# Inverse transform of a sequence kernel: fp32 products on unsplit spectra in place of three fp32r products, with its halves placed between the forward halves

## The edit

Each product with a high and a low part in `inverse` becomes one fp32 matmul of the unsplit spectrum `y_f` with the unsplit table `inv_sb`. ScalarE's `y_high` and GpSimd's `low_y` are gone, and VectorE writes its sums straight into `y_f`, of which there are two buffers. The table's high part is loaded on SyncE's queue, and the low part is added to it by an accumulating load issued by GpSimd. TensorE does half a `forward`, then half an `inverse`, for batches 1 and 2 with 0 and 1.

```diff
-        inv_hl = sb("inv_hl", [HALF, MF, 2 * LO], F32R)
-        yc, ys = sb("yc", [HALF, 2, CH]), sb("ys", [HALF, 2, CH])
+        inv_sb = sb("inv_sb", [HALF, MF, LO])
+        y_f = [sb("y_f0", [HALF, MF, CH])]
...
@@ sync
             sp.dma_start(wo_sb[:], wo).then_inc(wo_in, 16)
+            sp.dma_start(inv_sb[:], inv_parts[:, :, 0:LO]).then_inc(inv_high_in, 16)
...
@@ gpsimd
-            def low_y(b, k):
-
-                if b >= 2 and k == 0:
-                    pool.wait_ge(inv_mm, MC * (b - 2) + MC)
-                pool.wait_ge(yhi_done, 2 * b + k + 1)
-                pool.tensor_tensor(y_lo[b % 2][:, 2 * k:2 * k + 2], (yc, ys)[k][:],
-                                   y_hi[b % 2][:, 2 * k:2 * k + 2].bitcast(F32), ALU.subtract).then_inc(ylo_done, 1)
...
-            pool.wait_ge(g_mm, 2)
-            pool.dma_start(inv_hl[:], inv_parts).then_inc(inv_in, 16)
+            pool.wait_ge(inv_high_in, 16)
+            pool.dma_start(inv_sb[:], inv_parts[:, :, LO:2 * LO], accum_op=ALU.add).then_inc(inv_in, 16)
...
@@ tensor
                 if c == 0:
-                    pe.wait_ge(ylo_done, 2 * b + k + 1)
+                    pe.wait_ge((yc_done, ys_done)[k], b + 1)
...
                 for m in (2 * k, 2 * k + 1):
-                    hi, lo = (inv_hl[:, m, LO * p:LO * p + LO] for p in range(2))
-                    yh, yl = y_hi[b % 2][:, m, P * c:P * c + P], y_lo[b % 2][:, m, P * c:P * c + P]
-                    pe.matmul(o, yh, hi, start=m == 0, stop=False, skip_group_check=True)
-                    pe.matmul(o, yh, lo, start=False, stop=False, skip_group_check=True)
-                    mm = pe.matmul(o, yl, hi, start=False, stop=m == MF - 1, skip_group_check=True)
+                    mm = pe.matmul(o, y_f[b % 2][:, m, P * c:P * c + P], inv_sb[:, m], start=m == 0, stop=m == MF - 1,
+                                   skip_group_check=True)
...
-            forward(1)
-            inverse_all(0)
-            forward(2)
-            inverse_all(1)
+            forward(1, (0, 1))
+            inverse_half(0, 0)
+            forward(1, (2, 3))
+            inverse_half(0, 1)
+            forward(2, (0, 1))
+            inverse_half(1, 0)
+            forward(2, (2, 3))
+            inverse_half(1, 1)
             prep_att(0)
...
@@ scalar
-            def y_high(b, k):
-                if b >= 2:
-                    act.wait_ge(inv_mm, MC * (b - 2) + MC)
-                act.wait_ge((yc_done, ys_done)[k], b + 1)
-                act.activation(y_hi[b % 2][:, 2 * k:2 * k + 2], (yc, ys)[k][:], ACT.Copy).then_inc(yhi_done, 1)
...
@@ vector
-                if b >= 1:
-                    dve.wait_ge(ylo_done, 2 * b - 1 + k)
+                if b >= 2 and k == 0:
+                    dve.wait_ge(inv_mm, MC * (b - 2) + MC)
                 dve.wait_ge(even_used, 2 * b + k + 1)
                 dve.wait_ge(odd_used, 2 * b + k + 1)
                 p = 4 * b + 2 * k
-                dve.tensor_tensor((yc, ys)[k][:], pr[p % PR][:], pr[(p + 1) % PR][:], (ALU.subtract, ALU.add)[k]
+                dve.tensor_tensor(y_f[b % 2][:, 2 * k:2 * k + 2], pr[p % PR][:], pr[(p + 1) % PR][:], (ALU.subtract, ALU.add)[k]
                                   ).then_inc((yc_done, ys_done)[k], 1)
```

More of the change, by code:

```diff
@@ L86, in build @@
         raw.close()
-        inv_hl = sb("inv_hl", [HALF, MF, 2 * LO], F32R)
-        yc, ys = sb("yc", [HALF, 2, CH]), sb("ys", [HALF, 2, CH])
         PR = 3
         pr = [sb(f"pr{r}", [HALF, 2, CH]) for r in range(PR)]
-        y_hi = [sb("y_hi0", [HALF, MF, CH], F32R)]
-        y_lo = [sb("y_lo0", [HALF, MF, CH], F32R)]
+        inv_sb = sb("inv_sb", [HALF, MF, LO])
+        y_f = [sb("y_f0", [HALF, MF, CH])]
         first = ExitStack()
@@ L134, in build @@
         first.close()
-        y_hi.append(sb("y_hi1", [HALF, MF, CH], F32R))
-        y_lo.append(sb("y_lo1", [HALF, MF, CH], F32R))
+        y_f.append(sb("y_f1", [HALF, MF, CH]))
+        sb("past_first", [HALF, MF, CH])
         y_sb = sb("y_sb", [P, MC, TOK])
@@ L197, in build @@
         w1_in = [sem(f"w1_in{h}") for h in range(4)]
-        lag_dft_in, fwd_hl_in, inv_in = sem("lag_dft_in"), sem("fwd_hl_in"), sem("inv_in")
+        lag_dft_in, fwd_hl_in, inv_high_in, inv_in = (
+            sem(n) for n in ("lag_dft_in", "fwd_hl_in", "inv_high_in", "inv_in"))
         w2_in = [sem(f"w2_in{h}") for h in range(2)]
@@ L226, in build @@
         yc_done, ys_done = sem("yc_done"), sem("ys_done")
-        yhi_done, ylo_done, inv_mm = sem("yhi_done"), sem("ylo_done"), sem("inv_mm")
+        inv_mm = sem("inv_mm")
         w2_hi_done, w2_lo_done = sem("w2_hi_done"), sem("w2_lo_done")
@@ L403, in _ @@
             pool.tensor_tensor(spec[0:1, 0], spec[0:1, 0], row_sb[:, R_BR:R_BR + CH], ALU.add).then_inc(spec_bias, 1)
-            pool.wait_ge(g_mm, 2)
-            pool.dma_start(inv_hl[:], inv_parts).then_inc(inv_in, 16)
+            pool.wait_ge(inv_high_in, 16)
+            pool.dma_start(inv_sb[:], inv_parts[:, :, LO:2 * LO], accum_op=ALU.add).then_inc(inv_in, 16)
             low_eo(1)
             low_w1(0)
-            low_y(0, 0)
-            low_y(0, 1)
             low_eo(2)
-            low_y(1, 0)
             low_w1(1)
-            low_y(1, 1)
             low_eo(3)
             low_w1(2)
-            low_y(2, 0)
             low_w2(0)
-            low_y(2, 1)
             low_w1(3)
-            low_y(3, 0)
             low_w2(1)
-            low_y(3, 1)
             def add(t, e):
@@ L589, in u_chunk, with forward @@
                               hl1[t][:, 0], hl1[t][:, 1], True, True).then_inc(u_mm, 1)
-            def forward(b):
-                for m in range(MF):
+            def forward(b, ms=range(MF)):
+                for m in ms:
                     f = slice(HALF * m, HALF * m + HALF)
@@ L715, in _, with inverse_half @@
                 u_chunk(k)
[L717 to L720, removed]
-            forward(1)
-            inverse_all(0)
-            forward(2)
-            inverse_all(1)
+            def inverse_half(b, k):
+                for c in range(MC):
+                    inverse(b, k, c)
+            forward(1, (0, 1))
[6 more added lines that the diff above has]
+            inverse_half(1, 1)
             prep_att(0)
@@ L994, in _ @@
             u_silu(2)
-            y_high(0, 0)
             u_silu(3)
@@ L998, in _ @@
             u_silu(5)
-            y_high(0, 1)
             eo_high(2)
@@ L1003, in _ @@
             w1_high(3)
-            y_high(1, 0)
             w1_high(4)
             w1_high(5)
-            y_high(1, 1)
             eo_high(3)
@@ L1011, in _ @@
             w2_high(1)
-            y_high(2, 0)
             w1_high(7)
-            y_high(2, 1)
             prep_sq(0)
             prep_rstd(0)
-            y_high(3, 0)
             w2_high(2)
@@ L1020, in _ @@
             w2_high(3)
-            y_high(3, 1)
             def hidden(j):
```

## The computation

```python
h = tok_ref(x, W, b)                       # (32, 248, 128)
xn = layernorm(h)
u = silu(xn @ Wu.T + bu); v = silu(xn @ Wv.T + bv)          # 384 channels
a = rpe_net(idx)                                            # 2*248 lags
y = rfft(v, m, axis=2) * rfft(a, m, axis=1)[None]
out = irfft(y, m, axis=2)[:, :, :n, :]
h = h + (u * out) @ Wo.T + bo
h = h + experts(layernorm(h))              # 8 experts of 128-512-128, top 2
```

## Where the time went without the edit

| what | value |
|---|---|
| median time | 183.74 us |
| the profiled execution: time, span of its slowest core (core 1) | 183.75 us, 182.0 us |
| spans of the other seven cores | 171.6 to 174.8 us |
| PE / DVE / ACT / POOL busy | 95% / 72% / 69% / 43% |
| granted clock from 50 to 92 us | 1.00 |
| chain that ended last, by engine | PE 78%, DVE 12%, issue 3%, POOL 3%, ACT 2% |
| y_lo on POOL (L397) | 4 records, 7.7 us in the page; 8 instructions are issued |

### Profiler output for the unedited kernel

One profiled execution on the slowest core, in us unless ns is written; L12 is line 12 of the kernel. 1 busy time (PEld: TensorE's weight loads), 2 busy tenths in 40 slices (PEclk: granted clock), 3 DMA queues, 4 the chain that ended last, 5 costly groups with the idle time before them and its releaser, 6 DMA issues.

```text
span 182.0 us, 2540 instructions; the slowest of 8 cores (171.6 to 182.0 us)
## 1 busy us (share of the span) xinstructions
PE 173.1 (95%) x800; PEld 137.4 (75%) x800; DVE 131.9 (72%) x264; ACT 125.7 (69%) x226; POOL 77.7 (43%) x74
## 2 busy tenths in 40 slices
PE   6999999999999698999999999989999999999981
PEld 6433576989899566989888687858888888888871
DVE  6869344468999999857559475596888667667693
ACT  3442343479999873758688487868788888888850
POOL 7309024004576767653008718443312233331293
PEclk9999999999999999999999999999999999999998
DMA  4999720002990438977172000000001850000001
GB/s 72 283 290 270 173 86 3 0 0 42 250 272 4 61 63 140 282 151 115 44 295 113 4 0 0 2 0 0 4 0 29 244 235 0 4 2 0 0 0 56
DMA packets 4703, 16.31 MB, mean 90 GB/s; under 512 B 605, under 2 KB 1117, under 8 KB 4434
## 3 DMA queue, kind: packets, MB, share of 16 engines
q1 hardware_dynamic: 3538, 11.54, 20.9%
q0 software_dynamic: 1152, 4.62, 13.7%
HBM read 15.62 MB, written 0.54 MB: 89 GB/s over the span
## 4 chain that ended last, share of the span: by engine, by line
PE 78%; DVE 12%; issue 3%; POOL 3%; ACT 2%; DVEq 0%; POOLq 0%; ACTq 0%
PE ps L756 7%; PE ps L760 7%; PE ps L757 7%; PE ps L805 7%; PE ps L779 7%; PE ps L778 7%; PE ps L476 3%; PE ps L482 2%; PE ps L489 2%; PE ps L519 2%; PE ps L452 2%; PE ps L625 2%; PE ps L546 2%; PE ps L454 2%; PE ps L453 2%
## 5 line engine op out<-in xcount | busy, mean ns | idle before, releaser
L1430 DVE TENSOR_TENSOR hid_lo<-hid,hid_hi 128x496 fp32r<-128x496 f32 x63 | 47.1, 749 | 25.1 <-ACT hid_hi L1035 24.6
L1029 ACT ACTIVATE hid<-ps,start_sb 128x496 f32<-128x496 f32 x64 | 43.2, 676 | 18.1 <-PE ps L760 16.0
L434 POOL TENSOR_TENSOR h<-h,scaled 128x496 f32<-128x496 f32 x15 | 25.7, 1716 | 57.7 <-DVE scaled L1388 57.7
L1035 ACT ACTIVATE hid_hi<-hid 128x496 fp32r<-128x496 f32 x63 | 38.4, 609 | 0.0
L756 PE MATMUL ps<-hl,w_hi 128*128 128x496 f32 x64 | 26.3, 410 | 0.0
L778 PE MATMUL ps<-hid_hi,w_hi 128*128 128x496 f32 (+1 forms) x68 | 25.5, 375 | 0.0
L779 PE MATMUL ps<-hid_hi,w_lo 128*128 128x496 f32 (+1 forms) x68 | 25.4, 374 | 0.0
L760 PE MATMUL ps<-hl,w_hi 128*128 128x496 f32 x64 | 24.8, 387 | 0.0
L757 PE MATMUL ps<-hl,w_lo 128*128 128x496 f32 x64 | 24.7, 386 | 0.0
L805 PE MATMUL ps<-hid_lo,w_hi 128*128 128x496 f32 x60 | 23.3, 388 | 0.6 <-DVE hid_lo L1430 0.6
L625 PE MATMUL ps<-inv_hl,y_hi 124*128 124x248 f32 x48 | 14.5, 302 | 1.8 <-POOL y_lo L397 1.8
(11 more groups left out here) (207 smaller groups left out, 349.6 us busy)
## 6 DMA issues: line engine op xcount, KB each, us to landing
cb<-comb_dram SPq DMA_DIRECT2D x8, 496.0 KB, 6.6
w_lo<-w POOLq DMA_DIRECT2D x6, 512.0 KB, 6.6
w_raw<-w SPq DMA_DIRECT2D x4, 512.0 KB, 19.6
w_raw<-w SPq DMA_DIRECT2D x2, 1024.0 KB, 8.8
inv_hl<-inv_parts POOLq DMA_DIRECT2D x1, 961.0 KB, 7.3
xt<-x_t SPq DMA_DIRECT2D x2, 375.0 KB, 6.4
out_t<-h SPq DMA_DIRECT2D x2, 248.0 KB, 4.5
lag_table<-lag_dft SPq DMA_DIRECT2D x1, 480.5 KB
```

The costliest lines, as they stand in the source:

```text
L434: pool.tensor_tensor(h2[t][:], h2[t][:], scaled[e % 2][:], ALU.add).then_inc(added, 1)
L1029: act.activation(hid[j % NH][:], bank[k % 2][:, 0:TOK], ACT.Relu, bias=col(C_B1 + k)).then_inc(hid_r, 1)
L1035: act.activation(hid_hi[j % NR][:], hid[j % NH][:], ACT.Copy).then_inc(hid_h, 1)
L1430: dve.tensor_tensor(hid_lo[k % NR][:], hid[j % NH][:], hid_hi[k % NR][:].bitcast(F32), ALU.subtract).then_inc(hid_l, 1)
```

## A guess before measuring

From 51 to 81 us TensorE, VectorE and the spectra's split were taken to share the limit, then TensorE alone to the end; -1.7 + 1.3 + 0.4 + 0.3 = +0.3 us gave 184.0 us, range 182.6 to 185.4.

## Measured

Run time went up by 5.1%.

The changed kernel takes 193.4 us (median of 4 runs, 191.98 to 193.5) against 183.76 us before (4 runs, 183.59 to 183.87): a ratio of 1.0507, 95% interval 1.0458 to 1.0556. The forecast was 184.0 us, 182.6 to 185.4; the change is slower by 9.6 us.

What follows compares the result with a forecast made beforehand.

Steps and rivals of the forecast that it cites:

- The table's two loads have time to land and cost nothing: At the inverse table's load and accumulating load: both land before they are needed, adding nothing to the time.
- the rivals: Follow-ups' other explanations of the late table or loss: accumulating, 992 B pieces, copies beside it, or fp32 products and halves order.
- TensorE's price of the products: In the inverse: 0.415 us per fp32 product against 0.35 us for three fp32r, some 3.3 us over 48 products.
- The term for switching between fp32 and fp32r products, 0.3 us: On TensorE, where inverse and other products alternate: additional switches between the two kinds cost perhaps 0.3 us.
- The gain before the attention output: Before the attention output: h2, held up by the slow `ys` sum, comes about 1.7 us sooner.
- 1.3 us: After h2, up to the first expert matmul: 18 dearer products on TensorE give back 18 x 0.07, 1.3 us.
- +0.3 us: Whole kernel: 1.7 us gained, against 1.3 and 0.4 us for dearer products and 0.3 us for switches.
- The risk: Strongest way to the other side: VectorE, freed of contention, brings h2 forward by 3 us or so, giving 182.7 us.

## Review

### Why the prediction was wrong

It said that the kernel would take 184.0 us, 182.6 to 185.4, and it takes 193.4 us, against 183.76 us before. The main cause: the table of the inverse transform comes late. Its low part is added by an accumulating load that took 16.8 us, where the load of the whole split table had taken 7.3 us; TensorE waits 7.6 us for it at the first inverse product, and comes out of that wait at half clock. With the same two loads and only the source laid out so that each partition reads one contiguous run of 3968 B, the accumulating load took 5.8 us and the kernel 183.42 us.

**"The table's two loads have time to land and cost nothing": this step failed.** The prediction put them at nothing and gave them neither a row nor a duration. What differs from the old load, with half its bytes, is the access pattern: the source has both parts side by side in each row, so the low part is four pieces of 992 B to each of 124 partitions, where the old load was one contiguous run to each. During the slow stretch the DMA engines are 0.31 busy in the changed kernel, and 0.24 to 0.26 with a plain load, without accumulation, of the same pattern. The page "DMA: Bandwidth & Descriptors" of the Trainium skill, section "Why a DMA increments its semaphore by 16 and not by 1", says that a copy runs on the largest number of engines, up to 16, that divides the patterns' slowest dimension, and that some copies issued from GpSimd are given all 16 all the same. By that rule 124 partitions get 4 engines, 112 get 16 and the other 12 get 12. These traces agree: the plain load's share is that of 4 engines (the accumulating one's is that of 5, which stays open), and with the load cut into 112 and 12 partitions both parts landed in 8.3 us and the kernel took 183.8 us. GpSimd's loads of the same bytes to 124 partitions with one run to each took 4.4 to 8.4 us, so they are spread well; that exception was seen only for GpSimd's loads here. SyncE's load of the table's high part stood at a share of 0.25 from 28 to 32 us with four pieces to a partition and with one run alike, and cost the changed kernel nothing, as it was issued at 8 us and needed after 33 us.

Few engines are not the whole of the 16.8 us. The load's first data moved 5.6 us after its issue, behind a 1024 KB load of expert weights that was issued 0.7 us later, and then ran for 10.9 us. Cut into 112 and 12 partitions, they began after 1.5 us and ran for 6.9. Why the uncut load lost its place to the weights was not tried; its issue alone occupied GpSimd for 1.74 us, against 0.61 us for the load with contiguous rows.

**The same bytes in other forms tell the rivals apart.** A plain load of the short pieces took 14.6 us in its slowest core, and the kernel 192.33 us (two runs); so accumulating adds 2 to 4 us and is not the cause. Accumulating with pieces of 992 B but 112 and 12 partitions, or with one piece to a partition in four loads (each landed in 4.6 to 8.3 us in the slowest core, kernel 181.57 us), is fast; so the piece's size is not it either.

**The wait costs more than its length.** From batch 1's first forward product to the first expert product the changed kernel takes 38.87 us, and 28.71 us with both loads kept and the source in contiguous rows. The 10.16 us between them are the 7.6 us of waiting and 2.56 us of slow clock: the first inverse half takes 5.07 us at a granted clock of about 0.5, the level of 1.2 GHz, and the next takes 2.51 us at 1.0. The clock fell while TensorE did nothing, from 52.3 us on: it was 0.84 from 53 to 55 us and 0.50 from 55 us. The page "TensorE: Matmul & The Clock Gate" of the Trainium skill, section "What's actually happening", has the same two levels and the return to the lower one when the engine is idle; the trace agrees.

**TensorE's price of the products was right.** The prediction had 0.415 us for an fp32 product of 248 columns, from one of 496 columns, against 0.35 us for three fp32r products. Twelve records, that is six products, take 2.51 us: 0.418 us each. Against three fp32r products, nearer to 0.345 us, that is 3.5 us over 48 products, where 3.3 us were forecast. The page "FP8 and Floating Point Precision" of the Trainium skill, section "TensorE Precision Notes", says that a true fp32 product is four passes through the array. If each of the three fp32r products is one pass, four would be 0.46 us, an estimate; the traces' 0.418 us is 9% less, and the measurement decides.

**The term for switching between fp32 and fp32r products, 0.3 us, was not there.** Half a `forward` and half an inverse follow each other every 3.55 us (with one plain load of the unsplit table in contiguous rows, inverse halves start at 51.11, 54.67, 58.22 and 61.77 us), 2.51 us of it inverse and 1.05 us forward, the 1.04 us that six forward products also took before.

**The gain before the attention output was right in kind and a little large.** VectorE's sums beside `y_lo` had taken up to 2.50 us; without it they take 0.95 to 0.96 us. With that plain load, the centring product of tile 0's second norm comes 1.5 us sooner in the stage (18.80 us after batch 1's first forward product, 20.34 us before) and not 1.7 us. From there to the first expert product TensorE does dearer products, but takes only 0.7 us more (9.89 against 9.16 us) and not 1.3 us; the small fp32 products of the norm that stand among them take 2.42 us in place of 2.86, for a reason that is open. So the first expert product comes 0.8 us sooner (28.69 against 29.50 us); the last inverse half, inside the loop, gives half of it back (130.4 against 130.8 us to the end). In all eight cores the stage takes 29.48 to 29.59 us before and 28.69 to 28.70 us with the plain load. So the change without its late table is about 0.4 us faster, where the prediction had +0.3 us.

**The way in which it could have ended far slower was not named.** The risk was put into VectorE and TensorE, with a range of 1.4 us either side; a load in a new pattern on the critical path had no range of its own.

**The new order of halves brought nothing.** With the old order put back and the plain load kept, the same stage takes 28.72 us, against 28.69 us. With the late table it left work undone: behind the blocked inverse half lay the other half of `forward`, about 1 us for TensorE, and VectorE ran dry too, with no busy time from 55 to 65 us. The late table in the old order was not tried.

### What to carry to other kernels

A transfer whose source or target pattern changes has to be priced anew, even when it moves fewer bytes: look at the number of partitions, at the pieces to each, and at the DMA share while it runs alone. A share that stands at a quarter while a load runs alone says that it runs on few engines. For GpSimd's load, a contiguous row to each partition mended it here, and so did a cut at 112 partitions. For SyncE's, the contiguous row did not, so such a load has to be issued early. Look too at which load goes first when two are issued close together. And what waits for it pays twice if it is TensorE, once for the wait and once for the clock that it comes back with.

### What was not expected of the hardware

- The same 480.5 KB issued by GpSimd took 4.4 us as one contiguous row to each of 124 partitions and 14.6 us as four pieces of 992 B to each, at a DMA share of 0.24 to 0.26. Accumulating, it was 5.8 and 16.8 us.
- Cutting the accumulating load at 112 partitions brought 16.8 us down to 8.3 us with the same pieces.
- The uncut accumulating load also makes many more packets: GpSimd's queue shows 3008 in the changed kernel, 1552 with the same pieces cut at 112 partitions, and 1152 before. 1488 of them, in the slowest core, are packets of 8 B that come ahead of and among the first data. What they cost was not tried.
- Two loads issued 0.2 to 0.7 us apart did not always start in the order of their issue: of the accumulating load with contiguous rows, the packets began after 1.3 us where it went first and after 4.9 us where the 1024 KB weight load did.
- Alternating between fp32 and fp32r products every six products had no cost that the traces show: 2.51 us and 1.05 us make up the period of 3.55 us. The norm's small fp32 products took 2.86 us between fp32r inverse products and 2.42 us between fp32 ones; whether that is a price of switching was not tried.
